# Small loads issued by ScalarE instead of between two parts of x, in a triangle attention kernel

## What was changed

The fourteen small loads leave the sync engine's stream and are issued by ScalarE, ahead of its first copy. The sync engine issues the six parts of x one after another. Sizes, destinations, semaphores and waits stay as they are.

```diff
         @block.sync
         def _(sp):
-            loads = [(wq_sb[:, :], w_q), (wk_sb[:, :], w_k), (w_qk[C:P, :], w_k), (wv_in[0:C, :], w_v), (wv_in[C:P, :], w_v),
-                     (wg_in[0:C, :], w_g), (wg_in[C:P, :], w_g), (wo_sb[:, :], w_o),
-                     (bg_sb[:, :], b_g.rearrange("(p a) -> p a", a=1))]
-            keys = mask.rearrange("a (p b) -> p (a b)", b=1)
-            loads += [(wb_in[0:C, 0, :], w_b), (wb_in[C:P, 1, :], w_b)]
-            loads += [(mask_u8[:, 0:1], keys[0:P, :]), (mask_u8[0:JB, 1:2], keys[P:N, :]), (mask_u8[JB:P, 1:2], keys[P:N, :])]
             for b in range(XBLK):
-                if b == 1:
-                    for dst, src in loads:
-                        sp.dma_start(dst, src).then_inc(w_in, 16)
                 sp.dma_start(x_all[:, b * NBLK * PAIR:(b + 1) * NBLK * PAIR].rearrange("p (n w) -> p n w", n=NBLK),
                              x_rows(b * NBLK, NBLK)).then_inc(x_in[b], 16)
...
         @block.scalar
...
+            loads = [(wq_sb[:, :], w_q), (wk_sb[:, :], w_k), (w_qk[C:P, :], w_k), (wv_in[0:C, :], w_v), (wv_in[C:P, :], w_v),
+                     (wg_in[0:C, :], w_g), (wg_in[C:P, :], w_g), (wo_sb[:, :], w_o),
+                     (bg_sb[:, :], b_g.rearrange("(p a) -> p a", a=1))]
+            keys = mask.rearrange("a (p b) -> p (a b)", b=1)
+            loads += [(wb_in[0:C, 0, :], w_b), (wb_in[C:P, 1, :], w_b)]
+            loads += [(mask_u8[:, 0:1], keys[0:P, :]), (mask_u8[0:JB, 1:2], keys[P:N, :]), (mask_u8[JB:P, 1:2], keys[P:N, :])]
+            for dst, src in loads:
+                act.dma_start(dst, src).then_inc(w_in, 16)
             stage_and_flatten(0)
             act.wait_ge(w_in, 16 * LOADS)
```

## The computation

```python
g = groupnorm(x, 32 groups)                       # mean and variance over all pixels
bias = einsum('bijd,dh->bhij', g, w_b)
q, k, v = g @ w_q, g @ w_k, g @ w_v               # per row r: 192 queries and keys, 4 heads of 32
scores = q k^T * 32**-0.5 + bias, masked keys at -1e9
o = softmax(scores) v
out = x + (o * sigmoid(g @ w_g + b_g)) @ w_o
```

## Baseline

| | us |
|---|---|
| median of three runs | 691.9 |
| lowest, highest | 690.26, 692.55 |
| profiled execution, its time | 691.95 |
| profiled execution, its span | 690.1 |
| TensorE, VectorE, ScalarE, GpSimd busy | 616.0, 538.4, 487.8, 377.1 |

### Its profile

How to read it: one execution, slowest core, us unless ns; L and a number is a source line. 1 busy time by engine, 2 the same in 40 slices (tenths; PEclk the granted TensorE clock), 3 DMA queues, 4 the chain that set the end, 5 groups by cost and what they waited for, 6 DMA issues and landing times.

```text
span 690.1 us, 32895 instructions
## 1 busy us (share of the span) xinstructions
PE 616.0 (89%) x13396; PEld 415.0 (60%) x13396; DVE 538.4 (78%) x942; ACT 487.8 (71%) x762; POOL 377.1 (55%) x244
## 2 busy tenths in 40 slices
PE   2677589999999999999999999999999999999994
PEld 2453256666666666666666666666666666666662
DVE  3897548887887788878888778887888877888885
ACT  2588777777777777777777777777777777777771
POOL 1335336665556655566555665556655566555663
PEclk9999889999999999999999999999999999999998
DMA  5920111222222222222222222222222222222221
GB/s 168 327 69 24 27 32 49 66 60 64 68 68 58 62 63 68 68 62 58 63 68 68 57 59 67 68 68 60 60 63 68 68 56 58 68 68 66 60 55 45
DMA packets 56739, 47.94 MB, mean 69 GB/s; under 512 B 7104, under 2 KB 56704, under 8 KB 56704
## 3 DMA queue, kind: packets, MB, share of 16 engines
q1 hardware_dynamic: 56704, 47.48, 25.5%
HBM read 19.14 MB, written 9.44 MB: 41 GB/s over the span
## 4 chain that ended last, share of the span: by engine, by line
PE 56%; ACT 14%; DVE 13%; issue 11%; SPq 2%; ACTq 1%; DMA 1%; DVEq 0%; POOL 0%; POOLq 0%
PE ps L899 21%; PE ps L907 12%; PE ps L864 8%; ACT v_keys L503 7%; PE ps L872 7%; DVE den L681 6%; PE ps L856 5%; ACT o_sb L497 5%; DVE gn_part L572 4%; PE ps L922 2%; DVE x_all L620 1%; SPq L311 1%; PE ps L882 1%; DMA x_all<-in_x 1%; ACT x_sq L475 1%
## 5 line engine op out<-in xcount | busy, mean ns | idle before, releaser
L388 POOL TENSOR_TENSOR prob<-prob,ebias 128x1152 f32<-128x1152 f32 x96 | 254.5, 2651 | 254.0 <-ACT prob L515 254.0
L688 DVE RECIPROCAL rec<-den 128x192 f32<-128x192 f32 x192 | 257.5, 1342 | 0.0
L671 DVE SCALAR_TENSOR_TENSOR prob<-ps,mask_f,bias 128x768 f32<-128x768 f32 x192 | 154.8, 806 | 52.4 <-PE ps L856 49.8
L856 PE MATMUL ps<-qk 32*64 32x192 f32 (+1 forms) x3072 | 146.4, 349 | 6.3 <-issue 4.4
L515 ACT ACTIVATE prob<-ps 128x768 f32<-128x768 f32 x192 | 126.0, 656 | 14.7 <-PE ps L856 11.7
L497 ACT ACTIVATE o_sb<-ps 128x384 f32<-128x384 f32 x96 | 47.1, 490 | 117.3 <-DVE den L681 117.3
L856 PEld LDWEIGHTS ps<-qk 32*64 32x64 f32 (+1 forms) x3072 | 84.8, 158 | 69.3 <-DVE prob L671 39.1
L899 PE MATMUL ps<-prob,v_keys 128*32 128x192 f32 x1536 | 102.6, 330 | 18.1 <-ACT v_keys L503 16.2
L523 ACT ACTIVATE prob<-prob 128x1152 f32<-128x1152 f32 x96 | 113.6, 1184 | 0.5 <-DVE prob L671 0.5
L681 DVE SCALAR_TENSOR_TENSOR den<-e_gate,ps 128x192 f32<-128x192 f32 x192 | 59.4, 351 | 68.5 <-PE ps L907 68.5
L899 PE MATMUL ps<-prob,ones_e 128*32 128x192 f32 x1536 | 102.7, 326 | 0.0
(11 more groups left out here) (112 smaller groups left out, 541.7 us busy)
## 6 DMA issues: line engine op xcount, KB each, us to landing
x_dup<-x_all SPq DMA_DIRECT2D x192, 96.0 KB, 2.1
x_all<-in_x SPq DMA_DIRECT2D x6, 1536.0 KB, 13.2
x_nat<-in_x SPq DMA_DIRECT2D x96, 96.0 KB, 1.9
out<-o_out SPq DMA_DIRECT2D x96, 96.0 KB, 1.6
wv_in<-in_L_conv_w_v SPq DMA_DIRECT2D x2, 32.0 KB, 3.2
wg_in<-in_L_conv_w_g SPq DMA_DIRECT2D x2, 32.0 KB, 2.5
wq_sb<-in_L_conv_w_q SPq DMA_DIRECT2D x1, 32.0 KB, 6.9
wk_sb<-in_L_conv_w_k SPq DMA_DIRECT2D x1, 32.0 KB, 4.2
```

Source lines behind the costliest of these rows:

```text
L388: pool.tensor_tensor(part, part, ebias[:, :, :, :].rearrange("p h u n -> p (h u n)"), ALU.mult).then_inc(p_high, 1)
L671: dve.scalar_tensor_tensor(out=probs_of(par, heads, part), in0=scored(heads, part), scalar=mask_f[:, part:part + 1], in1=table, op0=ALU.mu ...
L688: dve.reciprocal(rec[:, par, r, :], den[:, r, :]).then_inc(rec_ok, 1)
L856: last = pe.matmul(dst, qk[rows, par, 1, r, keys], qk[rows, par, 0, r, :], start=True, stop=True, tile_position=(E * h, at))
```

## Forecast, written ahead of the run

The prediction took the kernel's start to be bound by waiting for x, then by VectorE. From 691.9 us it took 6.0 us of VectorE idling and added 0.5 us for delayed x: 686.4 us, range 684.8 to 698.

## Measured

Faster: a run takes 0.76% less time than it did.

The changed kernel takes 686.16 us (median of 8 runs, 684.25 to 688.51), the kernel before 691.29 us (8 runs, 689.82 to 692.98). The ratio is 0.9924, with a 95% interval of 0.9903 to 0.9944: 5.1 us faster. (The ratios here are those of the recorded comparison of the runs; they differ by up to 0.13% from the quotient of the two medians.) The profiled span fell from 690.1 to 684.4 us, and the busy times of the engines did not change (TensorE 616.1 us, VectorE 538.1 us, ScalarE 488.5 us).

The account below looks back on a forecast made before the run.

Parts of the forecast that it names:

- a second part of x that VectorE no longer waits for: Start of the kernel: without fourteen small issues ahead, the second part lands near 14 us, saving up to 6.0 us.
- ScalarE pays and nobody notices: Start on ScalarE: 14 issues, 10.7 us, delay its first copies to near 12 us, hidden by its wait for statistics.
- the break-even: Start on ScalarE: the change neither gains nor loses if ScalarE is free near 22 us.
- the pace of x: Loading of x at the start: five later parts take 17.46 us, 3.5 us each, below VectorE's 5.14 us.
- The other reading: Sync engine at the start: the first small issue's 2.84 us is the first part's hand-over still going on.
- The term that was mis-sized: Start, shared DMA engines: the small transfers delay x by about 0.5 us, set against the gain.
- The way to the other side: Start: ScalarE's issues wait behind parts of x, ScalarE free only near 30 us, about 699 us; chance of slower 0.33.

## Looking back

### Why the prediction was right

The prediction was 5.5 us of gain, from a second part of x that VectorE no longer waits for; measured were 5.1 us (691.29 to 686.16 us).

- **The main cause.** The kernel is faster because the second part of x arrives 5.13 us earlier. In the kernel before, VectorE had the statistics of the first part of x at 14.10 us and got the second only at 20.07 us, because the sync engine spent 1.26 to 11.99 us on fourteen small issues between the two. In the changed kernel the second part is there at 14.94 us, and VectorE waits 0.63 us for it instead of 5.97 us. What follows moves along: ScalarE's first write back that waits for the second part from 25.52 to 20.39 us, the normalisation by 5.3 us, and the long loop, whose own length stays at 605 to 606 us. The run that shows it left the small loads on ScalarE and held back only the second part of x: VectorE starts on it at 19.47 us, the normalisation moves back by 4.2 us, and the time is 690.44 us against 690.89 us before.
- **The issues cost about the same one place further back.** With the fourteen issues moved between the second and the third part, on the sync engine, VectorE waits 5.55 us for the third, and the time is 691.54 us against 690.89 us. With the fourteen behind all six parts VectorE has no gap, but ScalarE and TensorE wait 20.6 us for the weights, and the time is 703.79 us. Of the three places on the sync engine (the original one, one part further back, and last) none gave the gain; ScalarE as the issuing engine did.
- **ScalarE pays and nobody notices.** The forecast was that it would begin near 12 us and that this is hidden behind the wait for statistics. It began at 10.77 us, by two errors of the forecast that go opposite ways: its issues took 8.7 us and not 10.7 us, and behind them stands a table load of 1.28 us that the forecast had not counted (before, it ran at 0.74 us, in a wait). In the changed kernel's trace ScalarE still waits 2.63 us for VectorE before its first write back and 2.06 us for the statistics of the second part. With 4.65 us of copies added ahead of its work the time was 685.89 us, none lost. With 11.1 us it was 691.40 us, equal to before; the forecast had put the break-even at a ScalarE that is free near 22 us, and in that run it began at 21.92 us. So about 5.2 us of delay are hidden.
- **A reading that was off without harm** is the pace of x. The forecast took 3.5 us a part, from 17.46 us for five issues. That is a mean over issues of 0.59, 2.73, 4.55, 4.74 and 4.68 us; once several parts are in the queue the pace is 4.7 us, and 1,536 KB at the 327 GB/s of the trace are 4.8 us. It stays below VectorE's 5.14 us a part, with 0.4 us to spare and not 1.6 us. The other reading, that the 2.84 us of the first small issue were the hand-over of the first part still going on, fits: on ScalarE the same issue took 0.55 us, and the sync engine's issue behind the first part took 2.67 us.
- **The term that was mis-sized** is the 0.5 us by which the small transfers delay x, which was set without a working, so that it came this close is in part luck. The wait that is left before the second part is 0.63 us, and the first part landed at 9.10 us against 8.89 us, so 0.84 us together. With the small loads behind all six parts VectorE had no wait at all and was done with five parts at 34.11 us, against 35.48 us in the changed kernel. Where the first part lands differs from kernel to kernel by as much (7.98 and 8.49 us in two kernels that have only x in the queue at that time), so only the 0.63 us is surely the small loads'. It fits an estimate from the trace: the loads' queue moved 0.27 MB, and at the 327 GB/s at which x flows that is 0.8 us. The small loads themselves landed later, 6.3 us from issue for the gate weights against 2.5 us before, which nobody waited for.
- **The way to the other side** was a shared hand-over in which ScalarE's issues wait behind parts of x, at a price of about 699 us, just outside the range of 684.8 to 698 us that was given. For these fourteen it did not come about: they took 0.44 to 0.72 us each, against 0.43 to 0.60 us on the sync engine behind the first, although the sync engine was busy with its own issues of x from 0.73 to 24.85 us. But issues of ScalarE do slow down a little later, as the section on the hardware shows; with fourteen more of them the time was 692.65 us.

The Trainium skill, page "DMA: Bandwidth & Descriptors", section "Issuing engines are not separate DMA queues", says that transfers started by different engines run on the same 16 DMA engines and interleave, and that issuing on several saves only the time of initiating them. The traces agree in both: x slipped by about 0.63 us beside the loads, and the gain, 5.1 us, is the part of the issue time that VectorE had waited for. The page calls that time usually small relative to the DMA itself. For one load that holds here (0.43 to 0.60 us of issue, 1.9 us and more from issue to landing), but fourteen in a row made 10.7 us ahead of the second part for 0.27 MB, and the measurement decides.

### What to carry to other kernels

Count the issues in front of a transfer that somebody waits for: fourteen small ones cost some 0.6 us each here, far more than their bytes, and putting them one place further back in the same queue gained nothing. Move them to an engine that has a wait of its own at that time, and look for its slack in the waits of the trace first, then test it with an added delay (here the waits gave 5.3 us and the test 5.15 us, though not all of the waits were slack). Don't move small loads behind the large ones if a serial stretch starts with them: here that cost 12.9 us.

### What the runs showed of the hardware

- **Issues of two engines are not independent.** In a run that added fourteen more loads of 512 bytes to ScalarE's fourteen, the added issues went from 0.46 us to as much as 2.02 us, and the sync engine's issues of a part of x to 5.94, 6.84 and 8.49 us (at most 5.45 us in the changed kernel, 4.74 us without loads beside). The DMA engines moved less meanwhile. The columns below are the stretch, its us, then busy us and instructions of TensorE, its weight loads, VectorE, ScalarE and GpSimd, the granted clock, the mean busy share of the 16 DMA engines and GB/s. The first two lines are that run, the last is the changed kernel:

```profile
9.50:21.00 11.50, 0.77 (x3) 0.36 (x3) 9.62 (x60) 0.00 (x0) 0.71 (x2) 1.00 1.04 290
21.00:30.00 9.00, 6.88 (x35) 5.91 (x35) 5.21 (x32) 7.89 (x13) 2.82 (x9) 1.00 0.76 224
```

```profile
21.00:30.00 9.00, 8.60 (x44) 7.16 (x44) 9.00 (x58) 8.60 (x17) 4.38 (x14) 1.00 1.09 326
```

  The first of ScalarE's slow issues (1.18 us) begins at 12.15 us, when the sync engine is in its fourth part of x; the share is 1.14 there, so the DMA engines are no less busy than in the changed kernel. In the slowest, from 14.57 us on, it falls to 0.85 and 0.83. The sync engine's slowest issue, 8.49 us, begins at 21.6 us, when ScalarE has issued its last (21.06 us) but not all of them have landed. The fourteen loads of the change were all issued by 9.45 us, ahead of all that. What inside the chip is shared was not tested. The mean share does not tell whether single DMA engines were full, nor was it tested whether the small rows of the added loads (4 bytes each) or their number matters.
- **The sync engine runs ahead of the transfers, but not without limit.** With only x in the queue (the run with the small loads last) its six issues took 0.46, 2.47, 4.69, 4.74, 4.74 and 4.71 us, and VectorE's 5.14 us a part hid all of them. The first small load behind the six then took 4.76 us to be issued; behind two parts, in the run with the small loads between the second and the third, it took 4.60 us, behind one, in the kernel before, 2.84 us, and the small ones after it 0.43 to 0.60 us.
- **TensorE's clock fell in an idle stretch.** In the run with the small loads behind all parts of x, TensorE had no work between 21 and 30 us, and its granted clock was 0.52 of full speed there (close to the 1.2 GHz level); between 30 and 40 us, when work began again, it was 0.50. What ScalarE and TensorE did next was not slower as a whole for it: the write backs took 24.7 us, against 25.4 us in the kernel before.
